# An attention and mixture-of-experts block on one core: squares to ScalarE, one product to GpSimd, a new order of steps, later bias loads, and constant products on TensorE

## The chip, the cores and the metric

One NeuronCore of one Trainium2 chip runs the whole kernel. Times are device microseconds (us) of one execution. Five engines work side by side, each through its own queue of instructions: TensorE (PE, matmuls), VectorE (DVE), ScalarE (ACT), GpSimd (POOL) and SyncE (SP, here the issuer of most DMAs). Lower is better.

## The reference

The input `x` is 4 x 1024 tokens of 256 numbers, the context 4 x 154 tokens of 256. All is float32.

```
x = x + cross_attention(layernorm(x), ctx)           # 16 heads of 16, 154 keys
n = layernorm(x)
h = rmsnorm(n) * ln1
q, k, v = h @ Wq + bq, h @ Wk + bk, h @ Wv + bv      # 16 heads for q, 4 for k and v
q, k = rmsnorm(rope(q)) * qn, rmsnorm(rope(k)) * kn  # per head of 16
o = causal_softmax(q k^T / 4) @ v
n2 = n + (o * sigmoid(o @ Wg + bg)) @ Wo + bo
h2 = rmsnorm(n2) * ln2
e = argmax(h2 @ Wr + br)                             # 1 of 8 experts for each token
u1, u2 = h2 @ W1[e] + b1[e]                          # 512 each
x = x + n2 + (u1 * sigmoid(u2)) @ W2[e] + b2[e]
```

## The kernel before, in words

The 4096 tokens are 32 tiles of 128 (`T`), eight to a batch. The program has three stages.

**Attention, 0 to about 785 us of the trace.** Each tile X passes a chain of some thirty steps: cross attention (`q`, `split`, `turn_q`, `row`, `max`, `spread`, `key`, `exp_key`, `o`, `on`, `xo`, `x1`), then the inputs of self attention (`qkv`, `qkv_in`, `rope`, `h_rs`, `keys`, `turn_k`), then self attention as query tile Y (`qs_hi`, `prep`, `turn_qs`, then `scores`, `exp` and `values` for each pair of a query tile and a key tile, 36 pairs in a batch) and its end (`so_turn`, `s_on`, `gate`, `tanh`, `gt`, `wo`, `x2`, `square`, `base`, `s_rs`, `h2`, `store_base`, `store_h2`). The projections with float32 data are float32 matmuls; scores are bf16 matmuls on numbers split in three parts, and these parts are turned by DMA transposes that SP issues (`turn_q`, `turn_k`, `turn_qs`).

The order in which each engine takes its steps is fixed when the program is built. `work()` lists all steps, each with its engine, an assumed length, what it needs, and a rank (`when`). `Plan` then places them one by one: of all steps whose needs are met it takes the one that can start first by the assumed lengths, and among equals the one with the lower rank. `SHIFT` adds a number to the rank of a kind of step. The result is a list for each engine, and every engine works through its list strictly in order: a step that waits holds all that stand behind it on that engine.

Steps that the change touches:
- `rope` (DVE, L1361 on): waits for `qkv_in`, squares the 320 columns of queries and keys into `sq`, sums them by head into `hs` (L1368), and rotates `qkv` into `ra` (L1370 to L1376). For the first four tiles (`LEAD`) the square is the step `sq` on ScalarE (L1150 on), and `rope` waits for it first; for the other 28 it is one DVE instruction (L1367).
- `h_rs` (POOL, L716): the reciprocal root of `hs` for 20 heads.
- `keys` (DVE, L1377 on): norms the 64 key columns, splits them in three parts for `turn_k`, and last (L1385) writes the normed queries, 128 x 256, to `q_hat`, which releases `qs_hi` on ScalarE, then `prep` (DVE) and `turn_qs`.
- `load_biases` (SP, L628 on): after the last `keys`, eight DMAs of 640 KB each that spread the expert biases over all partitions into `b12`, whose room held small weights until then.
- `turn_qs` (SP, L638 on): the DMA transpose of a query tile.

**Routing, about 785 to 804 us.** The logits of the first 30 tiles (`LATE`) are routed early, in the attention stage (`choose`, `seen`, `ranks`, `places`, and `hots`, six groups of ten bf16 tiles that mark each token's row, written over rooms such as `Kx`). After the last tile's `h2` the same is done for two tiles: `choose`, two products on PE (L971, L972) and one more (L1001), then eight float32 products that clear the PSUM banks (L1004), while DVE computes the place of each expert's tiles and compares (L1534); 64 small bf16 products (L1013) give the row numbers, and POOL gathers rows by indirect DMA (L759).

**Experts, about 804 to 1047 us.** 39 tiles of 128 rows, in a loop over two tiles: bias into PSUM by ScalarE, eight matmuls of the first weights (L1030), the gate, four transposes, eight records of the second weights (L1041), result, scatter. Before it starts PE waits for all expert weights (`s_big`).

Of the kernel before, what the change touches and what calls it, by code (L numbers as in the profile page):

```python
# [9 lines left out]
ALU = mybir.AluOpType  # L10
# [3 lines left out]
P = 128  # L14
B, S, D = 4, 1024, 256
# [27 lines left out]
N_QS = 3  # L43
LATE = T - 2
LEAD = 4
X_EVERY, X_BATCH, KEYS_AT = 5, 40, 21

PE, DVE, ACTE, POOL, SP = "pe", "dve", "act", "pool", "sp"
# [5 lines left out]
NEVER = 1 << 50  # L54


SHIFT = {"base": 3.5, "exp_key": 0.5, "gt": -0.5, "h2": -2, "k_parts": -1.5, "keys": 0.5, "kv": -2, "kv_read": -3,
         "load_even": -1, "load_x_room": -3, "load_y_room": 3, "max": -1, "on": -3, "places": 0.5, "ranks": 1.5, "roots": 2,
         "stats0": -2.5, "turn_k": 3, "values": 2, "vr": -1, "x1_turn": -0.5, "y0": 1}


def work():
# [4 lines left out]
    def x(what, X, r=0):  # L67
        return (what, r, X % ST, X // ST) if X >= 0 else None
# [24 lines left out]
    def cross(X):  # L93
        t = lambda what, r=0: x(what, X, r)
        old = lambda what, n=1, r=0: x(what, X - n, r)
        k, b = X % ST, X // ST
        at = X_BATCH * b + X_EVERY * k
        add(DVE, 620, at, t("stats0"), old("rstd"), ("store_base", 0, k, b - 2) if b >= 2 else ("turn_q", 0, k, 0) if b else x("split", X - 1))
        add(POOL, 1750, at + 0.2, t("rstd"), t("stats0"), old("split", 2))
        add(PE, 970, at + 1, t("q"), old("turn_q", 2), take=M)  # L100
        add(DVE, 650, at + 2, t("q_read"), t("q"), t("rstd"), old("split"), free=[t("q")])
        add(ACTE, 800, at + 2.1, t("q_hi"), t("q_read"), old("turn_q"))
        add(DVE, 1450, at + 2.2, t("split"), t("q_hi"))
        add(SP, 60, at + 2.5, t("turn_q"), t("split"), old("key", 2, 2), lag=3900)
        for c in range(6):
            add(PE, 230 if c < 5 else 130, at + 4 + c / 3, t("row", c), t("turn_q"), ("Kx", 1, 0, b), take=M)
            add(DVE, 640 if c < 5 else 850, at + 4.5 + c / 3, t("max", c), t("row", c), old("max", 1, 5), old("shift"), free=[t("row", c)])
        add(PE, 160, at + 7, t("shift"), t("max", 5), take=M)
        add(DVE, 260, at + 7.5, t("shift_in"), t("shift"), old("spread", 1, 1), free=[t("shift")])
        for n in range(2):  # L110
            add(*((ACTE, 950) if n and X < LEAD else (DVE, 530)), at + 7.55 + 0.05 * n, t("spread", n), t("shift_in"))
        for n in range(3):
            add(PE, 480 if n < 2 else 330, at + 8 + n / 4, t("key", n), t("spread", min(n, 1)), take=U)
            add(ACTE, 1020 if n < 2 else 600, at + 8.2 + n / 4, t("exp_key", n), t("key", n), take=EX, free=[t("key", n)])
        add(PE, 2000, at + 9.5, t("o"), t("exp_key", 2), ("vr_read", 0, 0, b), take=M, free=[t("exp_key", n) for n in range(3)])
        add(ACTE, 600, at + 9.8, t("o_copy"), t("o"), old("o_turn"), free=[t("o")])
        add(PE, 950, at + 10.5, t("o_turn"), t("o_copy"), take=M)
        add(DVE, 700, at + 11, t("on"), t("o_turn"), old("on_turn"), free=[t("o_turn")])
        add(PE, 470, at + 11.5, t("on_turn"), t("on"), take=M)
        add(ACTE, 380, at + 11.8, t("on_copy"), t("on_turn"), old("xo"), free=[t("on_turn")])  # L120
        add(PE, 970, at + 12.5, t("xo"), t("on_copy"), take=M)
        add(DVE, 1050, at + 13, t("x1"), t("xo"), t("rstd"), old("y0"), free=[t("xo")])
        add(PE, 470, at + 13.5, t("x1_turn"), t("x1"), take=M)
        add(ACTE, 380, at + 13.8, t("x1_copy"), t("x1_turn"), old("qkv"), free=[t("x1_turn")])
        add(POOL, 1850, at + 13.6, t("roots"), t("x1"), old("rope", 2), old("yr", 2))
        add(POOL, 2000, at + 14.5, t("y0"), t("roots"))
        add(PE, 1450, at + 14.5, t("qkv"), t("x1_copy"), ("centre", 0, 0, 0), take=M)
        add(DVE, 900, at + 15.5, t("qkv_in"), t("qkv"), t("roots"), old("rope"), old("yr"), x("flush", ST * (b - 1) - 1), free=[t("qkv")])
        if X < LEAD:
            add(ACTE, 480, at + 15.55, t("sq"), t("qkv_in"), old("rope"))  # L130
        add(DVE, 2150 if X < LEAD else 2700, at + 15.6, t("rope"), t("sq") if X < LEAD else t("qkv_in"), old("keys"))
        add(POOL, 4050, at + 16, t("h_rs"), t("rope"))
        add(POOL, 600, at + 17, t("yr"), t("h_rs"), t("y0"))
        add(DVE, 2300, at + 17.5, t("keys"), t("h_rs"), old("turn_k"), ("prep", 0, k, b - 2) if b >= 2 else None)
        add(SP, 60, at + 18, t("turn_k"), t("keys"), ("scores", 2 * len(PAIRS) - 1, ST - 1, b - 2) if b >= 2 else None, lag=2700)

    pair = -1
# [1 line left out]
    def own(Y):  # L139
# [3 lines left out]
        n, b = Y % ST, Y // ST  # L143
        pair = max(pair + 1, X_BATCH * b + X_EVERY * n + KEYS_AT)
        last = lambda Z: ("scores", 2 * FIRST[Z % ST] + 2 * (Z % ST) + 1, Z % ST, Z // ST) if Z >= 0 else None
        add(ACTE, 800, pair - 3.1, t("qs_hi"), t("keys"), old("turn_qs"))
        add(DVE, 1450, pair - 3, t("prep"), t("qs_hi"))
        add(SP, 60, pair - 2.5, t("turn_qs"), t("prep"), last(Y - N_QS), lag=4500)
        for p in range(FIRST[n], FIRST[n] + n + 1):
# [40 lines left out]
    for j in range(NE):  # L190
        add(ACTE, 350, X_BATCH * 3 + 31 + 3 * j, ("load_even", j, 0, 0), x("h2", 3 * ST - 1), x("scores", 3 * ST - 1, 2 * len(PAIRS) - 1),
            x("so_turn", 3 * ST + j // 2) if j % 2 else x("h2", 3 * ST - 1 + j // 2))
    add(SP, 60, X_BATCH * 4 + 19, ("load_biases", 0, 0, 0), x("keys", T - 1), x("yr", T - 1))
    one = lambda what, r=0: (what, r, 0, 0)
    end = X_BATCH * 4 + 25
    add(DVE, 2300, end, one("choose"), x("h2", LATE - 1), x("keys", T - 1), x("prep", T - 1))
# [73 lines left out]
def build(nc, a, out):  # L270
    ctx = ExitStack()
    with ctx:
# [270 lines left out]
        def row(b, j, of):  # L543

            return of[:, (b % 2) * ST + j]
# [113 lines left out]
        def _(pool):  # L659
# [28 lines left out]
            for what, r, k, b in plan.steps[POOL]:  # L688
# [25 lines left out]
                    pool.tensor_tensor(y, y, b_o[:], ALU.add).then_inc(ev("y0_biased"), 1)  # L714
                if what == "h_rs":
                    root("h_ms", X + 1, h_rs[:], hs[:], EPS_RMS, "h_rs")  # L716
                if what == "yr":
                    pool.wait_ge(ev("ratio"), X + 1)
                    pool.tensor_scalar(row(b, k, yr_all), qkv[:, QK:QKR], ratio[X % 2][:], None, ALU.mult).then_inc(ev("yr"), 1)
                    pool.wait_ge(ev("yr"), X + 1)  # L720
                    pool.tensor_tensor(row(b, k, yr_all), row(b, k, yr_all), r_const[:], ALU.add).then_inc(ev("yr_const"), 1)
# [73 lines left out]
        def _(pe):  # L795
# [178 lines left out]
            def sums():  # L974
# [9 lines left out]
                                   start=(k == 0), stop=(k == 1), skip_group_check=True)  # L984
                mm.then_inc(ev("sums"), 1)

            pe.sem_inc(ev("so_T"), 1)
            for what, r, k, b in plan.steps[PE]:
                if what == "sums":
                    sums()  # L990
                if what == "ranks":
                    dst = take("ranks", 0, 0, 0)
                    pe.wait_ge(ev("seen"), 1)
                    ranks(dst[:, 0:LATE * NE], 0, LATE).then_inc(ev("ranks"), 1)
                ctx_step(what, r, b)
                cross_step(what, r, k, b)
                own_step(what, r, k, b)

            pe.wait_ge(ev("late_seen"), 1)
            ranks(ps_m[0][:, 0:(T - LATE) * NE], LATE, T)  # L1000
            pe.matmul(ps_m[0][:, 64:64 + NE], ones[:], seen[:, T - 1], start=True, stop=True, skip_group_check=True).then_inc(ev("late_ranks"), 1)  # L1001
            for i in range(N_BUFS[U]):
                for half in range(2):
                    mm = pe.matmul(ps_u[i][:, half * HID:(half + 1) * HID], identf[:], E[3][:, 0:HID], start=True, stop=True)  # L1004
            mm.then_inc(ev("bits_set"), 1)

            for g in range(4):
                pe.wait_ge(ev("hot"), g + 1)
# [2 lines left out]
                for t in range(g * G, (g + 1) * G):  # L1011
                    for n in range(2):
                        mm = pe.matmul((ps_o, ps_m[1])[n][:, 0:MT], hot[t][:, n], flat_hot[:, t], start=(t == 0), stop=(t == T - 1), skip_group_check=True)  # L1013
            mm.then_inc(ev("ids_ps"), 1)
            pe.wait_ge(ev("experts"), 1)
            pe.wait_ge(s_big, (NE + NE + NE) * 16)

# [210 lines left out]
        def _(dve):  # L1228
# [68 lines left out]
            def cross_step(what, c, k, b):  # L1297
# [63 lines left out]
                if what == "rope":  # L1361
                    i, rd, _, after = turn("qkv", 0, *at)
                    dve.wait_ge(rd, after)
                    if X < LEAD:
                        dve.wait_ge(ev("sq"), X + 1)
                    else:
                        own.link(stt(sq[:], qkv[:, 0:n], 1.0 / HD, qkv[:, 0:n], ALU.mult, ALU.mult))  # L1367
                    dve.tensor_reduce(out=hs[:], in_=heads(sq[:]), axis=AX.X, op=ALU.add).then_inc(ev("h_ms"), 1)  # L1368

                    tt(heads(ra[:]), heads(qkv[:, 0:n]), rope_c[:, k:k + 1].to_broadcast([P, NH2, HD]), ALU.mult)  # L1370
                    for half in range(2):
                        o, f = half * (HD // 2), (1 - half) * (HD // 2)
# [1 line left out]
                        ins = tt(heads(rb[:])[:, :, o:o + HD // 2], heads(qkv[:, 0:n])[:, :, f:f + HD // 2], sn, ALU.mult)  # L1374
                    own.link(ins)
                    own.link(tt(ra[:], ra[:], rb[:], ALU.add))  # L1376
                if what == "keys":  # L1377
                    each = lambda lo, hi: h_rs[:, lo:hi].rearrange("p (h d) -> p h d", d=1).to_broadcast([P, hi - lo, HD])
                    dve.wait_ge(ev("h_rs"), X + 1)
# [2 lines left out]
                    if X > 0:  # L1382
                        dve.wait_ge(s_ks, 16 * X)
                    parts(own, ks_tok, P, KV, ra[:, D:n], ks_rest, 1.0, done="ks_split", **KP)
                    tt(heads(row(b, k, q_hat)), heads(ra[:, 0:D]), each(0, H), ALU.mult).then_inc(ev("q_hat"), 1)  # L1385

            def own_step(what, k, b):
                at = (k, b)
# [273 lines left out]
```

## Time and profile before

| what | us |
|---|---|
| median of 3 runs | 1047.71 |
| lowest and highest run | 1047.38, 1053.75 |
| profiled execution, its own time | 1048.97 |
| profiled execution, span of the trace | 1047.2 |
| PE busy | 937.5 |
| DVE busy | 719.9 |
| ACT busy | 587.2 |
| POOL busy | 551.0 |

The profiled execution is 1.8 us longer than its span (what lies before the first and behind the last instruction) and 1.3 us above the median. "Busy" is the time in which an engine has an instruction under way; matmul records overlap, and each moment counts once. A line such as L814 is a line of the kernel; helpers (`project` L814, `turn_blocks` L809, `parts` L1239 to L1248, `copy` L1075, `root` L684 and L686) serve many steps. Tensors that live in lent rooms show the room's name: `W` for rooms in the expert weights' space (`q_hat`, `xb`, `y0` among them), `b` for those in `b12`.

### The profile page before, as it was taken

The page shows a single profiled execution, that of the slowest core. Times are in us where ns is not written, and L with a number is a line of the kernel's source. Part 1 is how long each engine was busy: PE and PEld are TensorE (multiplying, and loading weights), DVE is VectorE, ACT ScalarE, POOL GpSimd, SP SyncE. Part 2 cuts the span into 40 slices and gives each one's busy share as a digit, 9 for nine tenths or more (in the row PEclk, how much of TensorE's full clock was granted, in tenths as well). Part 3 has the DMA queues.
Part 4 walks back from the last instruction along what each step waited for, and adds up shares of the span by engine and source line. Part 5 has one row for each costly group of instructions (what it writes and reads, how often), then busy time and mean ns, then how long its engine had stood idle before and what let it go on. Part 6 is the DMA issues. An engine that isn't in the chain of part 4 may idle for free.

```text
span 1047.2 us, 21463 instructions
## 1 busy us (share of the span) xinstructions
PE 937.5 (90%) x6800; PEld 529.9 (51%) x6801; DVE 719.9 (69%) x1915; ACT 587.2 (56%) x819; POOL 551.0 (53%) x762
## 2 busy tenths in 40 slices
PE   5677899999989999998999999899775999999995
PEld 3454555545546555555545544443223666666663
DVE  4678878888878988887897878675364444444442
ACT  0355667777757778685877777578651322222220
POOL 4167656666655757674766657567102344444441
PEclk8698989999999999999999999999896999999998
DMA  7425444253423525432343334551953122222220
GB/s 198 101 57 91 93 81 92 51 97 74 99 62 73 107 48 96 82 76 62 61 91 81 62 64 91 159 122 41 314 193 101 56 67 68 67 68 67 68 67 29
DMA packets 194138, 93.70 MB, mean 89 GB/s; under 512 B 157984, under 2 KB 187040, under 8 KB 194048
## 3 DMA queue, kind: packets, MB, share of 16 engines
q1 hardware_dynamic: 182816, 70.94, 30.7%
q0 software_dynamic: 4992, 15.34, 4.9%
q10 hardware_dynamic: 6240, 6.27, 2.2%
q8 instruction: 50, 0.82, 0.3%
q14 instruction: 40, 0.33, 0.1%
HBM read 41.01 MB, written 13.76 MB: 52 GB/s over the span
## 4 chain that ended last, share of the span: by engine, by line
PE 60%; DVE 17%; issue 9%; POOL 4%; DMA 4%; ACT 2%; SPq 2%; ACTq 1%; DVEq 0%; POOLq 0%
PE ps_u L1030 13%; PE ps_m L814 9%; PE ps_o L947 8%; PE ps_u L932 7%; PE ps_m L1041 6%; PE ps_m L809 5%; PE ps_m L864 3%; PE ps_u L874 2%; PE ps_m L898 2%; PE ps_m L892 2%; DVE mx L1317 2%; DMA W<-qs_tok 1%; DMA token_rows<-h 1%; ACT E L1090 1%; POOL h_rs L686 1%
## 5 line engine op out<-in xcount | busy, mean ns | idle before, releaser
L1090 ACT ACTIVATE E<-ps_u 128x1024 f32<-128x1024 f32 (+1 forms) x384 | 370.3, 988 | 114.2 <-PE ps_u L932 66.6
L947 PE MATMUL ps_o<-E,Va 128*32 128x512 f32 x1152 | 156.9, 616 | 3.6 <-POOL E L733 2.4
L1030 PE MATMUL ps_u<-W,E 128*128 x312 | 142.0, 598 | 0.6 <-DVE E L1553 0.6
L1317 DVE TENSOR_REDUCE mx<-ps_m 128x3 f32<-128x462 f32 x192 | 109.4, 579 | 40.8 <-PE ps_m L864 39.0
L932 PE MATMUL ps_u<-W 97*128 97x512 bf16 x396 | 119.8, 387 | 10.9 <-DMA W<-qs_tok 6.5
L814 PE MATMUL ps_m<-b 128*128 128x256 f32 (+1 forms) x384 | 124.0, 448 | 4.0 <-DVE b L1340 1.1
L686 POOL TENSOR_TENSOR h_rs<-safe_h_rs,minus_half 128x20 f32<-128x20 f32 x32 | 117.7, 3679 | 2.7
L1075 ACT ACTIVATE ps_u<-b 128x1024 f32 x39 | 40.0, 1028 | 110.8 <-DVE E L1564 94.9
L733 POOL TENSOR_SCALAR_AFFINE_SELECT E<-E 128x1024 f32<-128x1024 f32 x64 | 72.5, 1135 | 35.7 <-ACT E L1090 35.7
L1030 PEld LDWEIGHTS ps_u<-W,E 128*128 128x128 f32 x312 | 56.9, 192 | 57.9 <-issue 57.9
L814 PEld LDWEIGHTS ps_m<-b 128*128 128x128 f32 x384 | 70.1, 197 | 29.8 <-DVE mx L1317 4.1
L864 PE MATMUL ps_m<-Kx,W 96*128 96x154 bf16 x512 | 68.4, 239 | 18.7 <-issue 8.1
L1041 PE MATMUL ps_m<-W,E 128*128 x312 | 73.9, 380 | 0.9 <-DVE E L1568 0.9
L1075 ACT ACTIVATE b<-ps_m 128x256 f32<-128x256 f32 (+1 forms) x96 | 43.7, 455 | 52.1 <-PE ps_m L898 38.0
L932 PEld LDWEIGHTS ps_u<-W 97*128 97x128 bf16 x396 | 32.0, 99 | 69.5 <-issue 36.2
L864 PEld LDWEIGHTS ps_m<-Kx,W 96*128 96x128 bf16 x512 | 41.9, 100 | 49.9 <-issue 16.5
L1553 DVE COPY E<-ps_m 128x256 f32<-128x256 f32 x39 | 16.6, 425 | 68.7 <-PE ps_m L809 68.7
L1209 ACT ACTIVATE E<-ps_u 128x512 f32<-128x512 f32 x39 | 23.3, 597 | 69.1 <-PE ps_u L1030 69.1
L725 POOL TENSOR_TENSOR base<-W 128x256 f32<-128x256 f32 x32 | 24.2, 755 | 69.3 <-DVE W L1414 49.1
L1041 PEld LDWEIGHTS ps_m<-W,E 128*128 128x128 f32 x312 | 56.3, 190 | 7.7 <-issue 1.6
L684 POOL TENSOR_SCALAR safe_rstd<-mv 128x1 f32<-128x1 f32 x32 | 8.7, 273 | 97.4 <-DVE W L1248 55.0
L759 POOL DMA_INDIRECT E<-token_rows,idx_in x39 | 39.0, 1001 | 34.1 <-POOL idx_in L748 29.1
(210 smaller groups left out, 1779.4 us busy)
## 6 DMA issues: line engine op xcount, KB each, us to landing
W<-in_L_ffn_W SPq DMA_DIRECT2D x16, 512.0 KB, 5.6
b<-in_b SPq DMA_DIRECT2D x8, 640.0 KB, 7.6
W<-in_x SPq DMA_DIRECT2D x32, 128.0 KB, 2.8
b<-in_xT SPq DMA_DIRECT2D x32, 128.0 KB, 2.7
token_rows<-base SPq DMA_DIRECT2D x32, 128.0 KB, 1.7
token_rows<-h SPq DMA_DIRECT2D x32, 128.0 KB, 1.7
W<-in_L_ffn_W ACTq DMA_DIRECT2D x8, 512.0 KB, 3.9
b<-in_xw SPq DMA_DIRECT2D x4, 256.0 KB, 3.8
```

Source lines behind the costliest of these rows:

```text
L686: pool.tensor_tensor(dst, safe[done][:, 0:w], minus_half[:, 0:w], ALU.pow).then_inc(ev(done), 1)
L733: pool.affine_select(out=e3, in_=e3, compare_op=ALU.is_ge, fill=0.0, base=0, pattern=[[0, 1024 // P], [1, P]], channel_multiplier=-1).then ...
L809: mm = pe.transpose(dst[:, k * P:(k + 1) * P], src[:, k * P:(k + 1) * P], identf[:])
L814: mm = pe.matmul(dst, xT_[:, k * P:(k + 1) * P], w[:, k], start=(k == 0), stop=(k == 1), skip_group_check=True)
L864: mm = pe.matmul(dst[:, (h % 3) * C:(h % 3 + 1) * C], q[0:RS, h], Kb[0:RS, h, 0:C], start=True, stop=True, skip_group_check=True)
L932: mm = pe.matmul(dst[:, (g % 2) * 512:(g % 2) * 512 + 512], Kst[0:RS + 1, b % 2, g, i * P:(i + 1) * P], Qs[Y % N_QS][0:RS + 1, HQ * g:HQ * ...
L947: mm = pe.matmul(ps_o[32 * g:32 * g + 32, :], Va[b % 2][:, i, g], E[e][:, (g % 2) * 512:(g % 2) * 512 + 512], start=(r == FIRST[n]), stop= ...
L1030: mm = pe.matmul(dst, xT[i][:, k * P:(k + 1) * P], w, start=False, stop=(k == 1), skip_group_check=True)
L1041: mm = pe.matmul(ps_m[2][:, 0:D], actT[:, k * P:(k + 1) * P], w, start=(k == 0), stop=(k == 3))
L1075: return act.activation(dst, src, ACT.Copy, scale=scale)
L1090: act.activation(E[e][:, 0:width], ps_u[i][:, 0:width], ACT.Exp).then_inc(rd, 1)
L1317: dve.tensor_reduce(out=mx[:, 3 * c:3 * c + n], in_=src, axis=AX.X, op=ALU.max).then_inc(rd, 1)
```

## The change

- `SQUARED = T`: the step `sq` on ScalarE exists for all 32 tiles, and `rope` waits for it.
- The last instruction of `keys` becomes a POOL step of its own, `q_hat`, which waits for `ra` to be whole (a new semaphore `roped`) and for `h_rs`. The next tile's `rope` waits for it before it writes `ra`.
- `SHIFT` has 59 entries in place of 22, most with other values.
- `load_biases` is placed after the last `turn_qs` in place of after the last `keys`.
- `heat` issues bf16 products of the 128 x 128 identity with 512 columns of `Kx[0]`, whose result nobody reads: 2 behind the last tile's last `values` (after two groups of `hots` are written), 2 behind its `so_turn`, 1 behind `s_on_turn`, 3 behind `gate`, 12 behind `wo`, 6 behind L1004, and 20 behind L1013.

```diff
+SQUARED = T
-SHIFT = {"base": 3.5, "exp_key": 0.5, "gt": -0.5, "h2": -2, "k_parts": -1.5, ...
+SHIFT = {"Kx": -7.5, "base": 8.5, "centre": -2, "choose": -18, "exp": 1, "exp_key": 1.5, "flush": -4.5, "gt": -8.5, "h2": -22,
+         "h_rs": -5, "hots": -6, "kT": 0.5, "k_hi": 1, "k_parts": -16.5, "keys": 2.5, "kv": -5, "kv_read": 22.5,
+         "load_even": -1, "load_x_room": -3, "load_y_room": 3, "mask": -12.5, "max": 1, "o_copy": -6.5, "on": -18,
...
+         "stats0": -7.5, "sums": 29, "tanh": -3, "turn_k": 12.5, "turn_qs": -4.5, "values": 1, "vr": 3, "vr_read": -1.5,
+         "wo": 0.5, "x1": -9, "x1_copy": -16.5, "x1_turn": 0.5, "x2": -16.5, "xo": 0.5, "y0": 2.5, "yr": -30}
...
-        if X < LEAD:
+        if X < SQUARED:
             add(ACTE, 480, at + 15.55, t("sq"), t("qkv_in"), old("rope"))
-        add(DVE, 2150 if X < LEAD else 2700, at + 15.6, t("rope"), t("sq") if X < LEAD else t("qkv_in"), old("keys"))
+        add(DVE, 2150 if X < SQUARED else 2700, at + 15.6, t("rope"), t("sq") if X < SQUARED else t("qkv_in"), old("keys"), old("q_hat"))
...
-        add(DVE, 2300, at + 17.5, t("keys"), t("h_rs"), old("turn_k"), ("prep", 0, k, b - 2) if b >= 2 else None)
+        add(DVE, 1850, at + 17.5, t("keys"), t("h_rs"), old("turn_k"))
+        add(POOL, 850, at + 17.2, t("q_hat"), t("h_rs"), ("prep", 0, k, b - 2) if b >= 2 else None)
...
-        add(ACTE, 800, pair - 3.1, t("qs_hi"), t("keys"), old("turn_qs"))
+        add(ACTE, 800, pair - 3.1, t("qs_hi"), t("q_hat"), old("turn_qs"))
...
-    add(SP, 60, X_BATCH * 4 + 19, ("load_biases", 0, 0, 0), x("keys", T - 1), x("yr", T - 1))
+    add(SP, 60, X_BATCH * 4 + 19, ("load_biases", 0, 0, 0), x("turn_qs", T - 1), x("yr", T - 1))
...
+                if what == "q_hat":
+                    pool.wait_ge(ev("roped"), X + 1)
+                    pool.wait_ge(ev("h_rs"), X + 1)
+                    if b >= 2:
+                        pool.wait_ge(ev("qs_split"), X - 2 * ST + 1)
+                    each = h_rs[:, 0:H].rearrange("p (h d) -> p h d", d=1).to_broadcast([P, H, HD])
+                    pool.tensor_tensor(row(b, k, q_hat).rearrange("p (h d) -> p h d", d=HD), ra[:, 0:D].rearrange("p (h d) -> p h d", d=HD),
+                                       each, ALU.mult).then_inc(ev("q_hat"), 1)
...
+            def heat(n, dst):
+                for _ in range(n):
+                    pe.matmul(dst, identb[:], rooms[0][:, 0:512], start=True, stop=True)
+
+            HEAT = {"values": 2, "so_turn": 2, "s_on_turn": 1, "gate": 3, "wo": 12}
...
+                if (k, b) == (ST - 1, B - 1) and what in HEAT and (what != "values" or r == last_pair(k)):
+                    if what == "values":
+                        pe.wait_ge(ev("row_hots"), 2)
+                    heat(HEAT[what], ps_u[0][:, 0:512])
...
             mm.then_inc(ev("bits_set"), 1)
+            heat(6, ps_m[2][:])
...
             mm.then_inc(ev("ids_ps"), 1)
+            heat(20, ps_m[2][:])
             pe.wait_ge(ev("experts"), 1)
...
-                    if X < LEAD:
+                    if X < SQUARED:
                         dve.wait_ge(ev("sq"), X + 1)
...
+                    wait(dve, ev("q_hat"), X)
                     tt(heads(ra[:]), heads(qkv[:, 0:n]), rope_c[:, k:k + 1].to_broadcast([P, NH2, HD]), ALU.mult)
...
                     own.link(tt(ra[:], ra[:], rb[:], ALU.add))
+                    dve.sem_inc(ev("roped"), 1)
...
-                    tt(heads(row(b, k, q_hat)), heads(ra[:, 0:D]), each(0, H), ALU.mult).then_inc(ev("q_hat"), 1)
```

## Rows read from the trace of the kernel before

**Rows 1.** Windows by stage: length, busy time of each engine, granted clock, DMA share, GB/s.
```profile
0.00:100.00 100.00, 67.87 (x560) 46.31 (x562) 69.48 (x184) 36.84 (x56) 46.09 (x80) 0.83 0.55 117
100.00:740.00 640.00, 599.13 (x5138) 327.25 (x5137) 519.66 (x1401) 459.97 (x651) 402.25 (x514) 0.99 0.40 82
740.00:804.00 64.00, 41.18 (x249) 15.37 (x247) 32.48 (x136) 28.55 (x38) 12.58 (x17) 0.82 0.66 225
804.00:1047.00 243.00, 229.31 (x858) 140.93 (x856) 98.23 (x195) 61.81 (x77) 90.13 (x152) 0.98 0.20 62
```
**Rows 2.** What PE waited for, 100 to 740 us: total, times, longest.
```profile
PE ps_m L814 <- DVE gt L1405: 9.0, 6, 3.1
...
PE ps_m L809 <- DVE qf L1308: 0.2, 1, 0.2
```
**Rows 3.** The lines of the moved work: duration in ns, minimum, median, maximum.
```profile
L1367 DVE SCALAR_TENSOR_TENSOR sq<-b x28: 475/492/953, 136.1 to 724.1; 128x320 f32<-128x320 f32 x28
L1385 DVE TENSOR_TENSOR W<-ra,h_rs x32: 410/419/422, 66.9 to 733.9; 128x256 f32<-128x256 f32 x32
L1154 ACT ACTIVATE sq<-b x4: 469/470/470, 59.1 to 111.9; 128x320 f32<-128x320 f32 x4
```
**Rows 4.** Groups of instructions on POOL, 100 to 740 us: busy, mean ns, idle before.
```profile
L712 POOL TENSOR_SCALAR W<-W,mv,roots 128x256 f32<-128x256 f32 x29 | 36.8, 1270 | 2.7
L714 POOL TENSOR_TENSOR W<-W,b_o 128x256 f32<-128x256 f32 x29 | 21.8, 752 | 2.4
```
**Rows 5.** A small DVE product: all its durations, and the timeline of one beside POOL.
```profile
L1381 DVE TENSOR_TENSOR ra<-ra,b x32: 224/226/1009, 65.6 to 731.0; 128x64 f32<-128x64 f32 x32
731.01 1.00 DVE L1381 TENSOR_TENSOR ra<-ra,b 128x64 f32<-128x64 f32 x1
730.75 1.18 POOL L733 TENSOR_SCALAR_AFFINE_SELECT E<-E 128x1024 f32<-128x1024 f32 x1
```
**Rows 6.** Timeline around the last query tile's transpose: start, length, engine, line.
```profile
735.31 5.09 SPq L632 DMA_DIRECT2D b<-in_b  x8
736.16 0.43 DVE L1248 TENSOR_TENSOR qs_tok<-W,qs_tok 128x256 bf16<-128x256 f32 x1
740.50 10.67 SPq L643 DMA_TRANSPOSE W<-qs_tok  x1
741.47 1.04 PE L932 MATMUL ps_u<-W 97*128 97x512 bf16 x4
753.20 1.87 PE L932 MATMUL ps_u<-W 97*128 97x512 bf16 x4 [6.45 <-DMA W<-qs_tok]
755.00 1.94 PE L947 MATMUL ps_o<-E,Va 128*32 128x512 f32 x8
```
**Rows 7.** DMA issues: KB each, median us from issue to landing.
```profile
W<-qs_tok SPq DMA_TRANSPOSE x22, 4.6
```
**Rows 8.** Window of the wait, columns as in Rows 1.
```profile
747.00:753.00 6.00, 0.00 (x0) 0.00 (x0) 0.12 (x2) 0.30 (x1) 0.00 (x0) 0.75 1.13 344
```
**Rows 9.** Timeline of PE and DVE in the routing, with like rows at full clock.
```profile
739.05 1.05 PE L814 MATMUL ps_m<-w_o,gt 128*128 128x264 f32 x4
782.24 2.10 PE L814 MATMUL ps_m<-w_o,gt 128*128 128x264 f32 x4 [1.11 <-DVE gt L1405]
788.76 0.61 PE L971 MATMUL ps_m<-qf,behind 128*128 128x16 f32 x2 [4.43 <-DVE rb L1518]
790.07 5.82 PE L1004 MATMUL ps_u<-E,identf 128*128 128x512 f32 x8
794.02 1.77 DVE L1534 TENSOR_TENSOR E<-tile_no,place_tile 128x312 bf16<-128x312 f32 x4
803.56 0.69 PE L809 MATMUL ps_m<-identf,E 128*128 128x128 f32 x2 [6.06 <-DMA E<-token_rows,idx_in]
804.87 5.26 PE L1030 MATMUL ps_u<-W,E 128*128 x8 [0.62 <-DVE E L1553]
811.95 3.60 PE L1030 MATMUL ps_u<-W,E 128*128 x8
```

More of the change, by code:

```diff
@@ L54 @@
 NEVER = 1 << 50
-SHIFT = {"base": 3.5, "exp_key": 0.5, "gt": -0.5, "h2": -2, "k_parts": -1.5, "keys": 0.5, "kv": -2, "kv_read": -3,
-         "load_even": -1, "load_x_room": -3, "load_y_room": 3, "max": -1, "on": -3, "places": 0.5, "ranks": 1.5, "roots": 2,
-         "stats0": -2.5, "turn_k": 3, "values": 2, "vr": -1, "x1_turn": -0.5, "y0": 1}
+SHIFT = {"Kx": -7.5, "base": 8.5, "centre": -2, "choose": -18, "exp": 1, "exp_key": 1.5, "flush": -4.5, "gt": -8.5, "h2": -22,
+         "h_rs": -5, "hots": -6, "kT": 0.5, "k_hi": 1, "k_parts": -16.5, "keys": 2.5, "kv": -5, "kv_read": 22.5,
+         "load_even": -1, "load_x_room": -3, "load_y_room": 3, "mask": -12.5, "max": 1, "o_copy": -6.5, "on": -18,
+         "on_copy": -12, "on_turn": 0.5, "places": -4, "prep": 1, "q": 0.5, "q_hat": 1, "q_hi": -2, "q_read": -3.5,
+         "qkv_in": 12.5, "qs_hi": 2.5, "ranks": 10, "roots": -2, "rope": -2, "s_on": 4, "s_on_copy": -5.5, "s_rs": 6,
+         "scale": -2.5, "seen": 15, "shift": 0.5, "shift_in": -9, "split": 14.5, "spread": -0.5, "sq": 1.5, "square": 15.5,
+         "stats0": -7.5, "sums": 29, "tanh": -3, "turn_k": 12.5, "turn_qs": -4.5, "values": 1, "vr": 3, "vr_read": -1.5,
+         "wo": 0.5, "x1": -9, "x1_copy": -16.5, "x1_turn": 0.5, "x2": -16.5, "xo": 0.5, "y0": 2.5, "yr": -30}
 def work():
```

## The prediction

> **What bounds the kernel now.** I read the windows by stage first. In the long attention stage, 100 to 740 us, PE is busy 599.1 of 640 us, DVE 519.7, ACT 460.0, POOL 402.3 [rows 1]. The reader should see that PE is full to 94% and that every other engine has slack, DVE least (120 us). So work taken from DVE does not come off the time: it can only shorten what PE waits for DVE. The table of waits gives that amount: 13 rows that name DVE, from 9.0 us for `gt` down to 0.2 us, together 22.6 us of PE's 40.9 idle us in that stretch [rows 1, 2]. The first 100 us hold another 32.1 us of idle PE [rows 1], much of it first loads. The experts are 229 of 243 us busy, at a mean clock of 0.98 [rows 1]; the change touches nothing in their loop. What lies between is the richest place: 740 to 804 us has 22.8 idle us of PE in 64, at a mean clock of 0.82 [rows 1]. I therefore read its timeline instruction by instruction.
>
> **The late bias loads.** The last query tile's parts are ready at 736.59 (736.16 + 0.43), but SP is issuing the eight bias loads since 735.31, 5.09 us long, and sends the transpose at 740.50, behind 5.1 MB of its own queue. It lands at 753.1 (SP is held 10.67 us, and PE's next matmul starts 6.45 us late, at 753.20) [rows 6]. The other transposes of this line take 4.6 us [rows 7]. With the loads behind the transpose it goes out at about 736.7 and lands at 741.3, over 5 us before PE asks for it at 746.75: the wait of 6.45 us goes wholly. While PE stands empty the granted clock falls (0.75 over 747 to 753, DMAs at 344 GB/s) [rows 8], and the four matmuls behind it take 1.87 us against 1.04 us for the same four at full clock, the values behind them 1.94 us, by that ratio 1.08 at full clock [rows 6]. That is 1.69 us more. Sum: **8.1 us**. What is late next is the ordinary pace of scores and exponentials. The moved step's eight issues now stand ahead of the stores of tile 29 and of the first four loads of second weights. In the old order these stood behind the same eight and behind the blocked transpose as well, so none comes later; nothing reads the biases before 804 us.
>
> **The constant products.** After the last tile's `gate` PE has little to do, and rows show what follows. The `wo` matmuls take 2.10 us at 782.24 against 1.05 at 739.05: 1.05 us on the path of the last tile. Three small products from 788.76 on take 1.31 us until L1004 starts at 790.07, about half of it at full clock: 0.65. L1004 then runs 5.82 us where eight records of the same shape in the expert loop take 3.60. DVE's comparisons end at 795.79 (794.02 + 1.77), and the row numbers only start then; with L1004 done 2.2 us sooner three quarters of the small products can run before that moment, so about 1.1 us is saved. The first expert tile takes 5.26 us against 3.60: 1.66; its two transposes 0.69 against 0.38 by the same ratio: 0.3 [rows 9]. If the added products keep the clock at 2.4 GHz, all of it comes: **4.8 us**.
>
> Their own price: a bf16 product of 512 columns costs 0.26 us (1.04/4) at full clock by the row that holds pipeline fill, 0.47 at 1.2 GHz (1.87/4) [rows 6]. Behind `wo` twelve cost 3.1 us in a wait that is 4.43 us long; behind L1013 twenty cost 5.2 us in a wait of 6.06 us for the gather; behind L1004 3.60 + 6 x 0.26 = 5.2 us stands beside 5.7 us of DVE work [rows 9]. So all are hidden, at full clock. At 1.2 GHz the same are 5.6, 9.4 and 8.6 us, and then the excesses 1.2, 3.3 and 2.9 us lie on the path: 7.4 us (a rival, below). The eight products behind `values`, `so_turn`, `s_on_turn` and `gate` lie in the copies of ACT and DVE between these steps and I cost them at nothing; without that cover they are 2.1 us. The added wait of PE on two groups of `hots` has nothing ahead of it to hold, since DVE writes them some 10 us sooner.
>
> **Squares on ScalarE.** DVE loses 28 instructions of 0.492 us by the median, 0.553 with the collisions (15.5 us); ACT gains 28 of 0.470 = 13.2 us [rows 3]. ACT is at 72% [rows 1] and goes to 74%. DVE's `rope` now starts with a wait for ACT, behind which all later steps of DVE stand (`max`, `split`, `on`), and for these PE waits. Between zero (the plan puts other DVE steps in between, as in the four tiles that did this already) and 1.5 us a tile (one exponential of ACT ahead, 1.02 us, and the square) I take 0.1, near the first, since those four tiles show no long stop.
>
> **Normed queries on POOL.** DVE loses 32 times 0.419 = 13.4 us [rows 3]. POOL gains 32 tensor products of 128 x 256; the nearest row is a tensor product of that size at 0.752 us, the far one 1.270 [rows 4]. I take 0.75: 24 us, and POOL goes from 63% to 67% [rows 1]. `q_hat` comes directly after `h_rs` and no longer behind DVE's key split, so `turn_qs` goes out earlier; that gains nothing where no tile but the last waits for it. The new wait of `rope` on the earlier tile's `q_hat` has been over for long in a steady order: nothing.
>
> DVE's relief is 15.5 + 13.4 = 28.9 us. Against it stands a collision that the rows show: a product of 64 columns takes 0.226 us as a rule, but 1.00 us when it starts at 731.01, just after POOL's mask (730.75 to 731.93) [rows 5]. If each added POOL step costs DVE between 0 and 0.38 us (half its length), that is 0 to 12 us; I take 3 us. The Trainium skill (SBUF — State Buffer, "SBUF: two separate sides") calls the pair of ports that DVE and GpSimd share an exclusive lock that is held for the whole instruction. The case of 1.00 us agrees; were every added POOL step to block DVE for half its length, the relief would be 17 us and the sum 2 us smaller.
>
> So DVE falls from 81% to 77% busy in the attention stage. Its ratio of load to slack goes from 4.3 to 3.4; if PE's waits for DVE follow that ratio, 22.6 us shrink by 22%, 4.9 us, and the first 100 us give another 1.0. ACT and POOL, fuller now, give back an estimated 1.4 us, a tenth of the 13.2 us that ACT gains. Net **4.5 us**. Bounds: nothing (PE waits move to the next engine), and all 22.6 us.
>
> **The new ranks.** They choose only among steps that can start at the same moment, so no work appears or goes. They decide where PE's remaining 40.9 + 32.1 idle us fall [rows 1]. I can't derive the new lists from the rows, and take 0, with 12 us to either side (a third of the stretch's idle time).
>
> **Sum.** 8.1 + 4.8 + 4.5 = 17.4 us. The profiled execution takes 1048.97 us, its span 1047.2; it becomes 1031.6, the span 1029.8. The median of the runs is 1.26 us below the profiled execution: **1030.3 us**.
>
> **Rivals.**
> - *Only the end gains.* PE is at 94% in the attention stage, and a freed DVE only lets it wait for another engine. For it: the waits of PE are spread over all engines. Against it: more than half of them name DVE. 1047.7 - 12.9 = 1034.8.
> - *The new order fills PE's idle time.* For it: 73 us of it are there. Against it: most gaps are shorter than 1 us. With 12 us more: 1018.3.
> - *The constant products stand in the way.* If they do not hold the clock, they cost 7.4 us and give nothing: 1030.3 + 4.8 + 7.4 = 1042.5. It decides in the gaps of 4 us in which PE has only them.
> - *ScalarE's square holds DVE (slower than before).* The wait at the head of `rope` stops DVE, in order, until ACT has finished an exponential and then the square: 1.5 us for each of 28 tiles is 42 us of DVE time, where only 28.9 were freed and DVE is the second fullest engine. Above about 1.0 us a tile DVE has more to carry than before. With three quarters of 42 us reaching PE, 31.5: 1030.3 + 4.5 + 31.5 = 1066; with half, 1055.8, which I take as its time. For it: DVE's 81%. Against it: the plan knows the square's length and puts it where ACT has room.
>
> **How the numbers follow.** Forecast 0.44, only the end 0.18, a better order 0.18, products in the way 0.10, the held DVE 0.10. The range of 8 in 10 reaches from 1014 (the better order, with 4 us of its own spread) to 1045 (products in the way and the like); the held DVE is left out, and some of the low side. About 1% is what a measurement of this kernel tells from no change: below 1037.2 lie the first three cases but a little of each: 0.76. Within 1%: 0.17. Above 1058.2: 0.07.
>
> **What would show it.** In the new profile the transpose of the last query tile should land within 5 us and ahead of the eight bias loads, with no PE wait on it; the clock should read 1.0 from there to the first expert tile, `wo` of the last tile 1.05 us, L1004 about 3.6, the first L1030 group 3.6; DVE's busy time should fall by about 26 us, ACT's rise by 13, POOL's by 24; PE's waits on DVE in the attention stage should be near 18 us. The forecast is wrong if DVE stands at L1368 for ACT, if PE's idle time in the attention stage grows, or if the expert stage, whose length I leave at 243 us, changes by more than its first tile.

## The result, and the profile after

The changed kernel takes 1064.17 us (median of 6 runs, 1058.71 to 1071.47), the kernel before 1050.09 in the same job (6 runs, 1047.38 to 1053.75): ratio 1.014, 95% interval 1.010 to 1.018. It is slower by 1.4%, where 1.7% faster was forecast. The profiled execution has a span of 1064.9 us, against 1047.2. Of all the runs below, one of e13_new_order was in a slower state with a longer time, and its figures leave that run out.

The work has moved as the change says: by the pages of the two profiles DVE is busy for 707.1 us, 12.8 less, ACT for 599.2, 12.0 more, POOL for 563.7, 12.7 more (26 less, 13 more and 24 more were forecast). The window of the attention stage tells where the time went (columns as in [rows 1]):

```profile
100.00:740.00 640.00, 581.33 (x5032) 319.98 (x5031) 503.09 (x1326) 454.67 (x655) 405.35 (x529) 0.98 0.38 79
```

In the attention stage PE is idle for 58.7 of 640 us, against 40.9 before [rows 1]. The stores of the tiles show a slow drift: that of tile 0's `h2` goes out 7 us later than before, that of tile 15 18 us later, that of tile 27 26 us later. PE's waits in this stretch (total, times, longest) have other heads than before [rows 2]:

```profile
PE ps_m L879 <- issue: 16.2, 10, 2.8
PE ps_u L889 <- DVE W L1359: 12.6, 22, 2.0
...
PE ps_m L829 <- DVE gt L1432: 0.3, 1, 0.3
```

L879 is `row`; "issue" stands for time in which the profile shows nothing that PE waited for. L889 is `key`, which waits for `spread` (L1359). In the kernel before PE waited 2.0 us there in this stretch; now it waits 22 times, half a microsecond each. And the wait for `gt`, the longest of before at 9.0 us [rows 2], has gone to 0.3. The gaps have not grown at one place: they have moved to others and become more. All waits that name DVE come to 29.4 us in this stretch, against 22.6 before.

The end went partly as forecast. Timeline of SP around the last transpose, then of PE behind the last tile and in the routing:

```profile
760.54 1.96 SPq L650 DMA_TRANSPOSE W<-qs_tok  x1
...
764.56 4.88 SPq L639 DMA_DIRECT2D b<-in_b  x8
```
```profile
799.88 0.66 PE L824 MATMUL ps_m<-identf,W 128*128 128x128 f32 x2 [3.82 <-DVE W L1427]
...
803.41 2.10 PE L829 MATMUL ps_m<-w_o,gt 128*128 128x264 f32 x4
810.62 3.68 PE L1028 MATMUL ps_u<-E,identf 128*128 128x512 f32 x8
...
824.16 3.70 PE L1056 MATMUL ps_u<-W,E 128*128 x8 [0.62 <-DVE E L1580]
```

The transpose goes ahead of the bias loads, and SP is held 1.96 us by it, not 10.67. The clearing products and the first expert tile run at full clock, 3.68 and 3.70 us against 5.82 and 5.26 [rows 9]. But PE waits 3.82 us for `s_on` (L1427) of the last tile, where the kernel before waited 0.90 us, and behind it `wo` takes 2.10 us, at the lower clock as before. The row of the kernel before:

```profile
779.35 0.41 PE L809 MATMUL ps_m<-identf,W 128*128 128x128 f32 x2 [0.90 <-DVE W L1400]
```

### The profile page after: what moved, and what is told of

The parts are those of the page before. It is cut to its first block, busy times and chain, and to the rows that moved or that the text cites. A ratio compares the mean times of both kernels' runs of the same rounds, so it can differ in the third digit from the quotient of the medians.

```text
span 1064.9 us, 21650 instructions
## 1 busy us (share of the span) xinstructions
PE 948.6 (89%) x6846; PEld 532.2 (50%) x6847; DVE 707.1 (66%) x1855; ACT 599.2 (56%) x847; POOL 563.7 (53%) x794
## 4 chain that ended last, share of the span: by engine, by line
PE 52%; DVE 17%; issue 12%; POOL 8%; DMA 4%; SPq 3%; ACT 3%; ACTq 1%; DVEq 0%; POOLq 0%
PE ps_u L1056 13%; PE ps_m L829 7%; PE ps_o L962 6%; PE ps_m L1067 6%; PE ps_u L947 5%; PE ps_m L824 4%; PE ps_m L879 2%; DMA token_rows<-h 2%; PE ps_m L913 2%; PE ps_m L907 2%; DVE mx L1343 2%; POOL h_rs L693 2%; ACT E L1116 2%; PE ps_u L889 2%; DVE ra L1408 1%
## 5 line engine op out<-in xcount | busy, mean ns | idle before, releaser
L829 PE MATMUL ps_m<-b 128*128 128x256 f32 (+1 forms) x384 | 126.2, 454 | 6.9 <-DVE b L1366 3.5
L879 PE MATMUL ps_m<-Kx,W 96*128 96x154 bf16 x512 | 68.1, 240 | 31.3 <-issue 19.7
L879 PEld LDWEIGHTS ps_m<-Kx,W 96*128 96x128 bf16 x512 | 42.8, 101 | 67.9 <-issue 35.8
L824 PE MATMUL ps_m<-identf,W 128*128 128x128 f32 x256 | 46.0, 284 | 12.0 <-DVE W L1427 8.2
```

Of the source, the lines that this page charges most:

```text
L824: mm = pe.transpose(dst[:, k * P:(k + 1) * P], src[:, k * P:(k + 1) * P], identf[:])
L829: mm = pe.matmul(dst, xT_[:, k * P:(k + 1) * P], w[:, k], start=(k == 0), stop=(k == 1), skip_group_check=True)
L879: mm = pe.matmul(dst[:, (h % 3) * C:(h % 3 + 1) * C], q[0:RS, h], Kb[0:RS, h, 0:C], start=True, stop=True, skip_group_check=True)
```

## The experiments

All times are medians beside runs of the kernel before on the same chip; the ratio is to that kernel. The versions ran in several jobs, so they compare better by their ratios than by their medians. Four parts had to be told apart: the end (bias loads, constant products), the ranks, the squares, the queries.

### The parts by themselves

**e1_end**: the kernel before with the two edits of the end.

```diff
-    add(SP, 60, X_BATCH * 4 + 19, ("load_biases", 0, 0, 0), x("keys", T - 1), x("yr", T - 1))
+    add(SP, 60, X_BATCH * 4 + 19, ("load_biases", 0, 0, 0), x("turn_qs", T - 1), x("yr", T - 1))
+            HEAT = {"values": 2, "so_turn": 2, "s_on_turn": 1, "gate": 3, "wo": 12}
```

> The kernel before with the two edits of its end alone: bias loads behind the last transpose, and the constant products. Theory A (the new ranks lose the time) and theory B (the moved work loses it) both leave this version with the forecast gain of the end, 8 to 13 us: 1037 to 1042 us, a ratio of 0.988 to 0.992. If the constant products do not hold the clock, 1042 to 1045. Were the end itself what makes the changed kernel slower, this one would be at 1055 or above.

1039.1 us, ratio 0.991 (0.988 to 0.994). The end gains 10 us, so it isn't what makes the changed kernel slower. Timeline of PE, which waits for `s_on` of the last tile, and then, in order of time, of SP, POOL and DVE before it:

```profile
772.39 0.66 PE L810 MATMUL ps_m<-identf,W 128*128 128x128 f32 x2 [4.94 <-DVE W L1412]
```
```profile
741.74 12.05 SPq L560 DMA_DIRECT2D W<-in_L_ffn_W  x4
...
757.33 0.43 SPq L652 DMA_DIRECT2D token_rows<-h  x1
```
```profile
764.68 0.73 POOL L726 TENSOR_TENSOR base<-W 128x256 f32<-128x256 f32 x1 [17.58 <-DMA token_rows<-h]
```
```profile
766.47 0.23 DVE L1434 SCALAR_TENSOR_TENSOR logits<-x2r,s_rs,b_r 128x8 f32<-128x8 f32 x1 [7.19 <-POOL s_rs L687]
```

These rows are one chain. SP still holds back the store of tile 29's `h2`: behind the bias loads it is held for 12.05 us by four loads of second weights, and sends the store only at 757.33. POOL's `base` of tile 30, whose input is ready at 756.95, waits for that store until 764.68. So POOL's `s_rs` comes late, and DVE, whose next step is `h2` of tile 30, stands for 7.19 us. The last two groups of `hots` (20 small instructions, 767.0 to 771.6) stand behind `h2`, and `s_on` of the last tile behind them.

**e2_ranks**: the kernel before with the new `SHIFT` and nothing else. It has 64 entries, not the 59 that the description of the change gives.

> The kernel before with the new ranks alone. Theory A: the ranks cost the attention stage about 24 us, so 1065 to 1075 us. Theory B: the ranks are neutral, 1044 to 1056 us.

1059.15 us, ratio 1.010 (1.007 to 1.012). The new ranks alone cost 10 us, more than theory B allowed and less than theory A wanted.

**e3_work**: squares of all tiles and normed queries moved, old ranks, old end (the diff is the change's, without `SHIFT`, `load_biases` and `heat`).

> The kernel before with the squares of all tiles on ScalarE and the normed queries on POOL, under the old ranks. Theory B (ScalarE and VectorE, each in strict order, now hold each other): 1065 to 1075 us. Theory A: 1040 to 1050 us, the relief of VectorE.

1064.77 us, ratio 1.014 (1.010 to 1.019). The moved work under the old ranks costs 15 us, a little below the range of theory B. Neither theory alone holds.

**e4_old_ranks**: the changed kernel with the old `SHIFT`.

> The changed kernel with the old ranks. Theory A: all other parts bring their gain, 1030 to 1040 us. Theory B: it stays slow, 1055 to 1067 us.

1056.46 us, ratio 1.007 (1.004 to 1.010): between the two theories. By its end it should be 10 us better than e3_work, and is 8.

### Which work, and is it the work?

When work moves, `work()` gets other lengths and needs, and `Plan` comes out with another order for every engine, even under the same ranks. So "the moved work costs" can mean two things. The next four runs part the two. In e7_squares_kept and e8_queries_kept the plan is made as for e1_end, and only then is the moved step put into the list of its engine:

```diff
         assert len(end) == len(todo)
+        for X in range(LEAD, T):
+            at = (0, X % ST, X // ST)
+            steps = self.steps[ACTE]
+            i = next(i for i, n in enumerate(steps) if begin.get(n, 0) >= end[("qkv_in",) + at])
+            steps.insert(i, ("sq",) + at)
```

(for the queries: `q_hat` into POOL's list, directly behind `h_rs`.) e5_squares and e6_queries have the same work and let the plan order it.

> The version with the new end alone (1039.1 us, ratio 0.991), plus the squares of all tiles on ScalarE, old ranks. If the squares are what costs in the moved work: ratio 1.000 to 1.010. If the queries are: 0.985 to 0.993.

> The version with the new end alone (ratio 0.991), plus the normed queries on POOL, old ranks. If the queries are what costs: ratio 1.000 to 1.010. If the squares are: 0.985 to 0.993.

> The same work as e5_squares, but every engine keeps the order of the version with the new end, and each square is put into ScalarE's list at the place where the plan has the input ready. Theory M (ScalarE and VectorE hold each other, whatever the order): as slow as e5_squares within 0.4%. Theory O (the plan, with other lengths, comes out with another order for all engines, and the ranks were fitted to the old one): ratio 0.985 to 0.993, the end's gain or more, whatever e5_squares gives.

> The same work as e6_queries, but every engine keeps the order of the version with the new end, and each POOL product stands right behind h_rs. Theory M (POOL's later steps, masks above all, come late and VectorE's rope waits): as slow as e6_queries within 0.4%. Theory O (another order): ratio 0.985 to 0.993.

| run | us | ratio | interval |
|---|---|---|---|
| e5_squares, order planned anew | 1041.01 | 0.993 | 0.990 to 0.997 |
| e7_squares_kept, order kept | 1040.24 | 0.994 | 0.991 to 0.997 |
| e6_queries, order planned anew | 1061.84 | 1.011 | 1.006 to 1.015 |
| e8_queries_kept, order kept | 1048.24 | 0.999 | 0.997 to 1.001 |

The squares cost nothing that can be told from the end alone (0.991), in either order. The queries cost 2% with the new plan and 0.8% with the order kept: more than half of their price is the order.

### The order with nothing else

**e9_order_1, e10_order_2**: e1_end with each of the 22 old rank numbers moved by half a unit, signs at random. No work is moved.

```diff
-SHIFT = {"base": 3.5, "exp_key": 0.5, "gt": -0.5, "h2": -2, "k_parts": -1.5, ...
+SHIFT = {'base': 3.0, 'exp_key': 0.0, 'gt': 0.0, 'h2': -2.5, 'k_parts': -1.0, ...
```

> The version with the new end (ratio 0.991), each of its 22 old rank numbers moved by half a unit up or down at random, work unchanged. Theory O (the old ranks were fitted, so any other order is likely worse): 5 to 20 us slower than the new end alone, ratio 0.995 to 1.010. If the order hardly matters: 0.988 to 0.994.

> As e9_order_1 with other random signs. Theory O: ratio 0.995 to 1.010, and a time that differs from e9_order_1 by some us. If the order hardly matters: 0.988 to 0.994.

1053.23 us (ratio 1.003, 1.000 to 1.007) and 1045.11 us (0.996, 0.994 to 0.999). Half a unit of rank, with no meaning to it, costs some 13 and 6 us against e1_end (by the ratios). Both random moves are slower, so the old ranks seem to stand in a narrow hollow. Whatever makes the plan come out otherwise, a rank or a length, can lead out of it.

### The square of order and work

**e13_new_order**: the plan of the changed kernel, order and all, then `sq` from the fifth tile on is dropped from ACT's list, POOL does nothing at `q_hat`, and DVE does both in `rope` and `keys`, as before. **e14_old_order**: the plan of e1_end, which is that of the kernel before but for SP's bias loads, then both moved steps put in as above. The new end is in both.

```diff
+        self.steps[ACTE] = [n for n in self.steps[ACTE] if n[0] != "sq" or ST * n[3] + n[2] < LEAD]
```

> The order of the changed kernel on every engine, with the work of the kernel before: squares from the fifth tile on and normed queries are back on VectorE, inside rope and keys. The new end is in both. Theory O (the order costs): as slow as the changed kernel or slower, ratio 1.008 to 1.025. Theory M (the moved work costs through its waits, whatever the order): near the new end alone, 0.990 to 1.000.

> The order of the kernel before on every engine, with all the moved work of the changed kernel put into it (each square at the place where its input is planned ready, each query product behind h_rs), and the new end. Theory O: near the new end alone, plus what the two parts cost singly with the order kept (0.3% and 0.8%): 0.990 to 1.003. Theory M: as slow as the changed kernel, 1.010 to 1.018.

| us (ratio) | work of before | moved work |
|---|---|---|
| order of before | e1_end 1039.1 (0.991) | e14_old_order 1040.36 (0.992, 0.989 to 0.995) |
| order of the change | e13_new_order 1063.0 (1.012, 1.007 to 1.018) | changed kernel 1064.17 (1.014) |

This settles it. Down the columns, the order costs 24 us by the medians and 23 by the ratios, whatever the work; along the rows, the work neither costs nor gains anything that can be told from the spread. Windows of the attention stage of e13_new_order, then of e14_old_order:

```profile
100.00:740.00 640.00, 578.97 (x5001) 317.87 (x5005) 511.24 (x1375) 438.77 (x623) 387.45 (x499) 0.98 0.38 79
```
```profile
100.00:740.00 640.00, 601.28 (x5161) 327.96 (x5161) 499.54 (x1351) 474.45 (x684) 425.16 (x546) 0.99 0.39 83
```

e14_old_order has 20 us less on DVE than the kernel before [rows 1], and PE gets through 2 us more in the stretch; against e1_end, whose PE is busy for 600.79 us there, it is 0.5. DVE's relief is real and buys next to nothing: PE's waits that name DVE come to 19.6 us, and to 19.1 in e1_end. DVE even waits for the squares there, as the waits of DVE in the same stretch show, and no loss can be measured for it:

```profile
DVE hs L1397 <- ACT sq L1183: 15.6, 18, 1.1
```

e13_new_order, with no moved work, has the same gaps of PE as the changed kernel, `row` and `key` at their head:

```profile
PE ps_m L872 <- issue: 13.8, 11, 3.0
PE ps_u L882 <- DVE W L1352: 12.3, 18, 1.8
```

e14_old_order holds the moved queries too, so the 0.8% of e8_queries_kept can't be a price of theirs that adds up. The ten runs of e8_queries_kept reach from 1040.7 to 1050.9 us, those of e14_old_order from 1035.6 to 1049.9. Where the 0.8% comes from is open.

### The plan's own times

The plan assumes a length for each step and so has its own time for the end of the last `so_turn`. Set beside the trace's end of the last `values` (some 1.5 us ahead of it), both in us:

| kernel | plan | trace |
|---|---|---|
| e1_end | 758.5 | 765.6 |
| e5_squares | 768.4 | 767.5 |
| e10_order_2 | 769.1 | 768.4 |
| e9_order_1 | 772.7 | 784.7 |
| e4_old_ranks | 767.7 | 786.6 |
| e6_queries | 769.2 | 796.1 |
| changed kernel | 758.3 | 794.2 |

All seven have the new end, so none holds the 6.45 us stall. For the moved work the new ranks bring the plan from 767.7 (e4_old_ranks) to 758.3, as good as the old ranks are for the old work. On the chip the same step goes from 786.6 to 794.2: 9 us gained in the plan are 8 us lost. Between these kernels the trace is anywhere from 1 us below the plan to 36 us above it.

### The end, once more

**e12_biases**: e1_end without the constant products. **e11_hots**: e1_end with the last two groups of `hots` behind the last tile's `s_on` and `gt`.

```diff
-        add(DVE, 2000, end, one("hots", c), one("places"), x("key", T - 1, 2), x("flush", 3 * ST - 1), x("turn_qs", T - 1))
+        add(DVE, 2000, end, one("hots", c), one("places"), x("key", T - 1, 2), x("flush", 3 * ST - 1), x("turn_qs", T - 1),
+            {4: x("s_on", T - 1), 5: x("gt", T - 1)}.get(c))
```

> The kernel before with the bias loads last alone, no constant products. By the rows of the new end the biases give 8.1 us less the 4.9 us that come back behind s_on, so 3 to 5 us: 1043 to 1046 us, ratio 0.994 to 0.997, and the constant products the rest. If the products do nothing: 0.991.

> The version with the new end, and the last two groups of hots placed behind the last tile's s_on and gt on VectorE. If the 4.9 us for which PE waits for s_on are VectorE's hots standing ahead of it, and the low clock behind it comes from that wait: 4 to 7 us faster than the new end alone, 1032 to 1036 us, ratio 0.983 to 0.988. If the gap has another cause: 0.990 to 0.992.

e12_biases: 1046.03 us, ratio 0.997 (0.994 to 1.000). The products make the other 0.6%: without them the clearing products take 6.47 us and the first expert tile 5.67, at the lower clock. The wait for `s_on` is here too, behind the same chain (POOL waits 18.0 us for the store, DVE 7.66 for `s_rs`). Timeline of PE in e12_biases:

```profile
771.61 0.66 PE L810 MATMUL ps_m<-identf,W 128*128 128x128 f32 x2 [5.84 <-DVE W L1401]
```

e11_hots: 1038.75 us, ratio 0.989 (0.982 to 0.995): 0.4 us better than e1_end by the medians, 2 by the ratios, below what was expected. The `hots` were indeed what stood ahead of `s_on`, but the gain did not follow:

```profile
772.23 0.41 PE L811 MATMUL ps_m<-identf,W 128*128 128x128 f32 x2 [0.59 <-DVE W L1413]
...
775.00 1.13 PE L816 MATMUL ps_m<-w_o,gt 128*128 128x264 f32 x4 [0.47 <-DVE gt L1418]
775.96 2.75 PE L991 MATMUL ps_u<-Kx,identb 128*128 128x512 bf16 x12
781.41 0.61 PE L973 MATMUL ps_m<-qf,behind 128*128 128x16 f32 x2 [2.70 <-DVE rb L1531]
...
782.72 6.40 PE L1015 MATMUL ps_u<-E,identf 128*128 128x512 f32 x8
```

The wait for `s_on` falls from 4.94 to 0.59 us and `wo` runs at full clock (1.13 us). But the moved `hots` now stand ahead of `x2` of the last tile, which starts 0.9 us behind the end of `wo` and not with it, and the twelve constant products, at full clock, end sooner. So PE waits 2.70 us behind them where it waited 1.36 in e1_end, and the clock falls in that gap instead, so that the clearing products take 6.40 us. Both versions beat the kernel before; the two can't be told apart.

## Why the prediction was wrong

**The step that failed** is the price of the order, under "The new ranks": it said "I can't derive the new lists from the rows, and take 0, with 12 us to either side (a third of the stretch's idle time)". Measured, the order costs some 23 us (the square above). Two things were wrong in it. An order can add idle time, not only place what is there: PE's idle time in the attention stage rose by 17.8 us. And the ranks are not the only thing that makes the order; the new lengths and needs of `sq` and `q_hat` change it as well. With the same work, the same end and the old ranks, e4_old_ranks, planned anew, has ratio 1.007 and e14_old_order 0.992: some 16 us come from planning anew. The new ranks add some 8 us to that (1.014), which lies within the 12 us. So the larger part belongs to the moved work, whose terms the prediction added up as if every list stayed as it was. A term whose sign and size could not be read should have set the range, and it was held to 12 us.

The prediction named two signs of being wrong that both came: PE's idle time in the attention stage grew, and DVE stood for ACT's square, 9.5 us in 13 waits in the changed kernel.

**The late bias loads**: right for the transpose, wrong for what is late next. The 6.45 us wait is gone, but I wrote that next comes "the ordinary pace", and of the stores of tile 29 only that they do not come later. They don't (757.33 in e1_end, 758.66 before), and that was not enough. The stall of PE had hidden how late this store is: DVE stood idle through it as well, for 11.20 us, and in the kernel before `x2` of tile 30 was ready only at 768.38, when the store had landed. With the stall gone POOL waits for the store, DVE for POOL, and PE's wait for `s_on` goes from 0.90 us to 4.94 in e1_end and 5.84 in e12_biases. 8.1 us forecast, 0.3% of the time measured, 3 us. No run sends the store ahead of the loads, so what that would give is not shown.

**The constant products**: 4.8 us forecast, 0.6% measured, 6 us, between ratios of separate jobs. The single terms: first expert tile 3.70 for 5.26 and the clearing products 3.68 for 5.82 came; the 1.05 us at `wo` did not, since the clock had fallen in the wait for `s_on`. Together the end gave 10 us where 12.9 were forecast.

**Squares and queries**: 4.5 us forecast, nothing measured (e14_old_order against e1_end). DVE's busy time did fall by 20 us in the stretch, more than half of PE's waits did name DVE, and yet they did not shrink with its load (19.1 us in e1_end, 19.6 in e14_old_order). They are waits for one step in a strict order, so a proportion between an engine's load and the waits for it did not hold here. The rival "Only the end gains" was right on this term.

Inside it the collisions of DVE with POOL were mis-sized: 3 us taken, between 0 and 12. The moved steps took 28.9 us of DVE. By the pages of the profiles its busy time fell by 21.9 us in the old order (718.9 in e1_end, 697.0 in e14_old_order), and by 12.4 in the new one (719.5 in e13_new_order, 707.1 in the changed kernel). So 7 and 16.5 us came back as longer DVE instructions. In the changed kernel those that ran beside the 32 new POOL products were together some 16 us longer than the median of their kind, in e14_old_order some 2 us. One case, in the changed kernel, of the product of 64 columns that takes 0.226 us as a rule [rows 5]:

```profile
83.59 0.62 POOL L730 TENSOR_TENSOR W<-ra,h_rs 128x256 f32<-128x256 f32 x1
83.73 0.56 DVE L1409 TENSOR_TENSOR ra<-ra,b 128x64 f32<-128x64 f32 x1
```

The rule of the shared ports (the Trainium skill, SBUF — State Buffer, "SBUF: two separate sides"), that the pair is held for the whole instruction, agrees with this row: the DVE product ends only behind the POOL product. No loss of time can be told from it, since e13_new_order without the POOL products is as slow.

**The rival that named the sign**, ScalarE's square holding DVE, had the wrong cause, and that its 1066 us lies near the measured time is luck. DVE does wait 15.6 us for the squares in e14_old_order, about 0.5 us a tile where 0.1 were taken, and that kernel is 0.8% faster than before all the same.

**The expert stage**: from the first expert tile to the end it is 240.7 us in the changed kernel and 242.3 before, as forecast.

## What to carry to other kernels

Where each engine works through a fixed list, treat the order as a part of its own: try moved work once with the old order kept and once planned anew, since the difference can be far more than what the work is worth. The planner's time did not rank these orders: it gives e1_end and the changed kernel 758 us each, and they lie 29 us apart on the chip. So ranks that a planner finds for new lengths have to be timed, several of them. When a stall near the end is taken away, ask what else it hid: here the same bulk loads also held back a store, another chain of waits began there, and more than half of the gain forecast for the loads was lost.

## What the runs showed of the hardware

The POOL product of 128 x 256 with a broadcast factor takes 0.62 us (L730 above), below the 0.75 us of the sum of two plain tensors of that size [rows 4].

Twelve constant products do not hold the clock by themselves. In e1_end they took 3.28 us, the first 1.1 of them at the granted clock of 0.50; then it was 1.00, PE stood for 1.36 us, and what followed ran at full clock. In e11_hots they ran at full clock in 2.75 us, PE stood for 2.70 us, and what followed ran at half.

Small transfers behind many bulk loads on SP's queue were late on their way as well as in their issue. The last transpose of the kernel before took 12.6 us from issue to landing, against 4.6 as a rule. The store of tile 29's `h2` in e1_end was ready at 740.25, went out at 757.33 and took 7.2 us to land, where the next ones take 1.7.
